# Expert weights in six DMAs per pair instead of two

**Profile.** How to read it: one execution, slowest core, us unless ns; L and a number is a source line. 1 busy time by engine, 2 the same in 40 slices (tenths; PEclk the granted TensorE clock), 3 DMA queues, 4 the chain that set the end, 5 groups by cost and what they waited for, 6 DMA issues and landing times.

```text
span 1938.9 us, 31864 instructions
## 1 busy us (share of the span) xinstructions
PE 1720.1 (89%) x10213; PEld 1363.0 (70%) x10213; DVE 1172.9 (60%) x2637; ACT 824.2 (43%) x2215; POOL 579.8 (30%) x460
## 2 busy tenths in 40 slices
PE   5899999999999999999999999999999977777776
PEld 4687878787878778777777878787878864333332
DVE  3556666667666766676767676767676654233332
ACT  2454544545455454545454445454545531111111
POOL 1133333333333333333333333333333321222222
PEclk9999999999999999999999999999999997888888
DMA  7300101010000000000000000000000046899985
GB/s 236 130 19 20 32 16 32 18 34 22 25 23 23 23 23 23 23 23 23 23 23 23 23 23 23 23 23 23 23 19 15 16 127 226 283 311 302 296 279 133
DMA packets 43297, 146.09 MB, mean 75 GB/s; under 512 B 5930, under 2 KB 11332, under 8 KB 36100
## 3 DMA queue, kind: packets, MB, share of 16 engines
q1 hardware_dynamic: 36004, 127.63, 20.1%
q0 software_dynamic: 7264, 18.09, 4.0%
HBM read 121.16 MB, written 24.54 MB: 75 GB/s over the span
## 4 chain that ended last, share of the span: by engine, by line
PE 55%; DMA 14%; DVE 14%; issue 9%; ACT 5%; DVEq 0%; POOL 0%; POOLq 0%; SPq 0%; ACTq 0%
PE bank L1149 42%; DMA out_rows<-ysum,si 13%; PE bank L1100 6%; DVE probTl L811 4%; ACT prob L671 3%; DVE negmax L801 2%; DVE xs L795 2%; ACT probTh L678 2%; PE bank L1141 1%; PE bank L1047 1%; DVE st L785 1%; DMA f_q<-in_wquery 1%; PE bank L1277 1%; DVE qpTl L900 1%; PE bank L1167 1%
## 5 line engine op out<-in xcount | busy, mean ns | idle before, releaser
L602 POOL TENSOR_TENSOR prob<-prob,rinv 112x1500 f32<-112x1500 f32 x128 | 344.3, 2690 | 775.4 <-DVE rinv L806 775.4
L671 ACT ACTIVATE prob<-bank,negmax 112x375 f32<-112x375 f32 x512 | 290.9, 573 | 366.1 <-DVE negmax L801 365.6
L801 DVE TENSOR_REDUCE negmax<-bank 112x1 f32<-112x375 f32 x512 | 263.3, 543 | 256.2 <-PE bank L1149 250.1
L678 ACT CAST probTh<-bank 125x448 fp32r<-125x448 f32 x384 | 205.1, 534 | 316.2 <-PE bank L1100 314.7
L1100 PEld LDWEIGHTS bank<-ident,prob 112*125 112x125 f32 x1536 | 221.0, 188 | 111.8 <-DVE probTl L811 100.9
L1100 PE MATMUL bank<-ident,prob 112*125 112x112 f32 x1536 | 234.3, 275 | 72.5 <-DVE probTl L811 72.5
L811 DVE TENSOR_TENSOR probTl<-bank,probTh 125x448 fp32r<-125x448 f32 x384 | 232.4, 618 | 60.6 <-ACT probTh L678 59.2
L1149 PE MATMUL bank<-w_oh,ctxTh 128*112 128x512 f32 x512 | 219.6, 429 | 2.1 <-DVE ctxTl L817 2.1
L1149 PE MATMUL bank<-w_ol,ctxTh 128*112 128x512 f32 x512 | 205.1, 401 | 0.0
L1149 PE MATMUL bank<-w_oh,ctxTl 128*112 128x512 f32 x512 | 204.7, 400 | 0.0
L1149 PE MATMUL bank<-kvTh,qpTh 128*112 128x376 f32 x512 | 188.0, 367 | 8.6 <-ACT prob L671 6.9
(11 more groups left out here) (142 smaller groups left out, 3135.7 us busy)
## 6 DMA issues: line engine op xcount, KB each, us to landing
w13s<-in_w SPq DMA_DIRECT2D x32, 1536.0 KB, 8.0
w2s<-in_w SPq DMA_DIRECT2D x32, 768.0 KB, 10.1
f_q<-in_wquery SPq DMA_DIRECT2D x16, 544.0 KB, 5.5
n_rows<-n2w SPq DMA_DIRECT2D x32, 252.0 KB, 2.4
xs<-in_x SPq DMA_DIRECT2D x32, 224.0 KB, 2.7
x<-in_x SPq DMA_DIRECT2D x32, 224.0 KB, 2.6
out_rows<-x SPq DMA_DIRECT2D x32, 224.0 KB, 2.3
kvin<-in_ctx SPq DMA_DIRECT2D x32, 187.5 KB
```

What stands on the lines that cost most here:

```text
L602: nc.gpsimd.tensor_tensor(prob[n % PB][:, :, :], prob[n % PB][:, :, :], rinv[:, n % 2, :].rearrange("s (h l) -> s h l", l=1).broadcast_to( ...
L671: nc.scalar.activation(prob[n % PB][:, j, :], banks[bank][0:S, 0:L], ACT.Exp, bias=negmax[:, n % 2, j:j + 1], accum_out=rsum[:, n % 2, j:j ...
L678: nc.scalar.copy(probTh[:, j, :], banks[bank][0:LP, 0:QT]).then_inc(prob_upper, 1)
L801: nc.vector.tensor_reduce(negmax[:, n % 2, j:j + 1], banks[bank][0:S, 0:L], AX.X, ALU.max, negate=True).then_inc(max_done, 1)
```

**Starting point.**

| | before |
|---|---|
| median of 3 runs | 1934.91 us |
| lowest and highest run | 1932.67 and 1942.44 us |
| span of the profiled execution | 1938.9 us |
| PE busy | 1720.1 us, 89% |
| DVE busy | 1172.9 us, 60% |
| ACT busy | 824.2 us, 43% |
| POOL busy | 579.8 us, 30% |
| DMA traffic | 146.09 MB, mean 75 GB/s |
| share of the chain that ended last: TensorE, DMA, VectorE | 55%, 14%, 14% |

**Reference program.**

```python
x = x + xattn(layernorm(x), ctx, Wq, w_kc_q, w_kc_kv, W_qr, W_kr, Wo)
# feed-forward part, T = 3584 tokens, E = 64 experts, K = 8, C = 64, D = 512, F = 192
probs = softmax(n2 @ router_w.T)
wts, idx = top_k(probs, 8)
wts = wts / sum(wts)
xg = zeros((E, C, D)).at[e_s, pos_c].add(where(valid, n2[tok_s], 0))
h = silu(einsum("ecd,efd->ecf", xg, w1)) * einsum("ecd,efd->ecf", xg, v1)
y = einsum("ecf,efd->ecd", h, w2)
x = x + zeros((T, D)).at[tok_s].add(y[e_s, pos_c] * where(valid, w_s, 0))
```

**Patch.** The load of w13s, one DMA with rows of 12288 bytes per partition, becomes four DMAs: one for each expert of the pair and each half of the four chunks of D, with rows of 3072 bytes. The load of w2s, one DMA with rows of 8192 bytes on 96 partitions, becomes two, one for each expert, with rows of 4096 bytes. Each expert of a buffer has its own semaphore, and TensorE waits for both experts where it waited for one load. The bytes and their places are the same.

```diff
@@ -424,8 +414,8 @@
         upto_done = sem("upto_done")
         row_step = sem("row_step")
         idx_done = sem("idx_done")
-        w13_in = [sem(f"w13_in{i}") for i in range(RING)]
-        w2_in = [sem(f"w2_in{i}") for i in range(RING)]
+        w13_in = [sem(f"w13_in{i}") for i in range(2 * RING)]
+        w2_in = [sem(f"w2_in{i}") for i in range(2 * RING)]
         gi_made = sem("gi_made")
         xg_in = [sem(f"xg_in{i}") for i in range(RING)]
         ones_made = sem("ones_made")
@@ -530,8 +520,11 @@
             group("last", NG - 1, False)
 
             def load_experts(p, k):
-                sp.dma_start(w13s[k][:, :, :, :], w13[p]).then_inc(w13_in[k], 16)
-                sp.dma_start(w2s[k][:, :, :, :], w2[p]).then_inc(w2_in[k], 16)
+                for c in range(0, DCH, 2):
+                    for a in range(2):
+                        sp.dma_start(w13s[k][:, a, c:c + 2, :], w13[p, :, a, c:c + 2, :]).then_inc(w13_in[2 * k + a], 16)
+                for a in range(2):
+                    sp.dma_start(w2s[k][:, a, :, :], w2[p, :, a, :, :]).then_inc(w2_in[2 * k + a], 16)
 
             bank, n = plan.use("last", 0, "qp", HP - 1, 1)
             sp.wait_ge(ready[bank], n + 1)
@@ -1270,7 +1263,8 @@
                     bank = UP + u
                     pe.wait_ge(free[bank], placed[bank] + up_before(it, k))
                     pe.wait_ge(free[GTR + u], placed[GTR + u] + same(it, k) + 1)
-                    pe.wait_ge(w13_in[k], it * 16 + 16)
+                    for a in range(2):
+                        pe.wait_ge(w13_in[2 * k + a], it * 32 + 32)
                     for c in range(DCH):
                         for a in range(2):
                             h = slice(a * CAP, (a + 1) * CAP)
@@ -1283,7 +1277,8 @@
                     pe.wait_ge(free[bank], placed[bank] + same(it, k) + 1)
                     bank = DOWN + u
                     pe.wait_ge(free[bank], placed[bank] + same(it, k))
-                    pe.wait_ge(w2_in[k % RING], (it + k // RING) * 16 + 16)
+                    for a in range(2):
+                        pe.wait_ge(w2_in[2 * (k % RING) + a], (it + k // RING) * 16 + 16)
                     for c in range(2):
                         for a in range(2):
                             h = slice(a * CAP, (a + 1) * CAP)
```

**After the run.** The edit cost 0.81% of the run time.

| | before | after |
|---|---|---|
| median | 1939.18 us (7 runs) | 1952.85 us (7 runs) |
| lowest and highest | 1932.67 and 1942.76 us | 1947.01 and 1964.20 us |
| ratio, 95% interval | | 1.0081 [1.0049, 1.0113] |
| span of the profiled execution | 1938.9 us | 1950.5 us |

The kernel is slower by 0.8%, about 14 us; 1917 us were forecast. Attention did not change: the last store of n_rows is issued at 1598.2 us before and at 1599.0 us after. From the first gather to the issue of the last scatter-add it is 314.4 us before (1616.76 to 1931.15) and 325.3 us after (1617.58 to 1942.87), so the stage of the experts holds 10.9 of the 11.6 us between the two spans.

What follows compares the result with a forecast made beforehand. Chained scatter-adds bound the experts' stage, then engine capacity would: 0.55 us saved on about 28 pairs, 15 us, plus a few from earlier gathers, together 18 us, giving 1917 us, 8 times in 10 between 1892 and 1937.

Steps and rivals of the forecast that it cites:

- What bounds the stage: Experts' stage: chained scatter-adds into out_rows bound each pair, 9.87 us, 9.04 of them transfer; afterwards the engines' capacity would.
- the capacity of the DMA engines: Experts' stage after the change: engines, already busy 92.4%, would hold each pair instead of the scatter-adds, at 9.45 us.
- The price of the short rows: Weight loads of the experts: short rows and more DMAs cost some 3% of the load, making it 7.2 us per pair.
- the forecast's own sum: Engine time per pair of experts after the change: 7.2 + 2.24 = 9.45 us, saving 0.55 us per pair.
- Turns by packet: DMA engines alternate weights and gather/scatter queues packet by packet; 14 packets cost 8.3 us before, about 4.3 us after.
- The way to the other side: No turns by packet: scatters keep 9 us, added DMAs and rows lengthen loads 0.4 us per pair, 1947 us; slower 0.10.

**Why the prediction was wrong.**

**What bounds the stage: right for the kernel before, not for the one after.** The forecast took the scatter-adds into out_rows for the chain that sets the end of the experts' stage, and contention with the weight loads for half of each one's time. So it was: a scatter-add took 9.0 us beside loads and 4.73 us without. After the change the scatter-adds were to land so early that the capacity of the DMA engines would hold a pair in their place. The engines did fill up, and they are never idle; but the chain that ended last still goes from scatter-add to scatter-add, and one took 9.6 us.

**The price of the short rows: the step that failed.** The forecast read 21.0 GB/s per DMA engine for rows of 2560 and 4352 bytes from the loads at the start of attention, and priced the shortened weight loads at 7.2 us per pair of experts, 3% more than before, and the whole pair at 9.45 us. Measured were 17.3 GB/s, which makes 8.5 us of load per pair (0.833 x 260 us for 60.05 MB, at 2.36 MB a pair), a quarter more than before, and a pair every 10.35 us against 10.04 us before. With 8.5 in place of 7.2 us the forecast's own sum gives 10.7 us, near the 10.65 us at which the late pairs follow each other. The loads at the start of attention fill all 128 partitions; w2 fills 96. With w2 written to 128 partitions too, short rows moved at 23.3 GB/s per engine and long ones at 24.1: there the 3% held.

**The main cause.** Loads of w2 into 96 partitions are slow, about 230 to 270 GB/s with nothing else in flight, where w13 into 128 gets 360 to 380, and with short rows the slow kind no longer runs by itself. Before, a pair's w13 had mostly gone through when its w2 began: both were in flight together, with the gathers and scatter-adds quiet, 11% of the time. With short rows it is 54% of the time, and the two together then move at 252 GB/s, w2's pace: the loads alone fell from 352 to 261 GB/s, the engines were never idle, and gathers and scatter-adds landed later. That the slow w2 is what turned the gain into a loss is shown by the same kernels with w2 written to 128 partitions, the same bytes, with TensorE reading other elements of them: there the six DMAs with short rows took 1903.85 us and the two with long rows 1919.01 us, a gain of 0.84%, where with w2 on 96 partitions they lose 0.81%. Neither the number of DMAs nor a cost per row explains it: six DMAs with long rows over all partitions ran at 0.9972 of the kernel before, and two DMAs with rows half as long as those of the change, twice as many, at about 1.002 in one run. That the loss comes by way of the mixture is read from the traces; no run changed the mixture alone.

**Turns by packet: without footing.** The forecast saw that an engine passed 426 rows of weights and 364 of gathers and scatter-adds, nearly as many, and inferred that it takes the two queues in turn, row by row, so that the 14 rows of a scatter-add would wait for 14 short ones of the weights, 4.3 us in all. The counts cannot show turns: they follow from what a pair loads, 256 rows of weights to 224 of the other queue before and 800 to 224 after (signals of completion counted), and 20343 to 5600 were measured after. And a scatter-add alone has 9 rows per engine; the other five are the gather's. The DMA view of the kernel before from 1925 to 1945 us, with two scatter-adds and nothing else, has 288 packets, 9 per engine for each:

```profile
q0 software_dynamic: 288, 0.52, 20.2%
...
out_rows<-ysum,si POOLq DMA_INDIRECT x2, 4.8
```

By the packet records, with no loads the first row of a scatter-add moved 2.1 us after its issue and all its rows passed in 2.3 us. Beside loads these were 5.2 and 3.6 us before and 6.3 and 2.5 us after (medians from 1650 to 1840 us). So the short rows did take 1.1 us off the passing, and the longer wait ahead of the first row took it back. With w2 on 128 partitions the wait was 4.9 us with long rows and 4.8 with short, the passing 3.5 and 2.8, and a scatter-add took 8.9 and 7.7 us: a gain of 1.2 us and not of half. What sets the wait ahead of the first row was not found.

**The way to the other side: right in direction, wrong in cause.** The forecast's slower case, 1947 us, had scatter-adds that keep their 9 us while added DMAs and rows lengthen the load by 0.4 us per pair. The time lay beyond it, and the load grew by 1.7 us per pair (6.8 to 8.5), but not through added DMAs or rows as such.

**What stays open.** Short rows set the mixture off in two DMAs as well as in six. Over the whole kernel they cost between nothing and 0.3% in two DMAs, in runs that scatter widely; in the one profiled execution of each, the stage of the experts took 314.4 us before, 325.3 with six DMAs of short rows and 328.2 with two, so what the order of the six DMAs adds, if anything, was not separated. Why long rows keep w13 and w2 apart is only argued: in the changed kernel, where weights were in flight over 99% of the time, the mixture grew from 31% to 95% of the time within 160 us, and in the kernel before, which was 8 to 24% of the time without them once the pairs were under way, it stayed low.

**What to carry to other kernels.**

Before a DMA is cut up, look at each kind of load alone in flight, by the GB/s of short slices of the profile: a rate that was read from loads of one shape does not price another, and the partitions that a load fills can weigh more than the length of its rows. A slow kind does little harm while it runs by itself at the end; what makes it overlap with the fast kind spreads its rate over both. Here the better repair would be at w2's 96 partitions, not at the rows; no run here shows a kernel that fills 128 with w2 and also multiplies by its elements in their order.

**What the runs showed of the hardware.**

The rate of a load, alone in flight, went by the partitions it fills: 378 GB/s for w13 over 128 partitions, 252 for w2 over 96, 217 for w13 cut into blocks of 32 neighbouring partitions, 192 for w2 in blocks of 48; and for w13 cut into DMAs of 32 partitions again, but every fourth of 128, 373. So it is not how many a DMA fills but where they lie.

The Trainium skill, in "SBUF — State Buffer", section "Door 1: The DMA port swizzle (why `[64,N]` ≈ `[32,N]`)", says that DMAs reach the partitions through 16 ports, that partitions 0 to 31 and 0 to 63 alike lie behind only 8 of them, and that 8 ports give about 218 GB/s. The 217 GB/s of the blocks of 32 agree. Of 96 partitions, by that page, 64 share 8 ports, so two thirds of the bytes pass through these; an estimate from this and the measured 217 is 326 GB/s for the whole load. The trace has 252, well below, and the 192 of the blocks of 48 are also below the 217 of 8 ports: the ports give the direction here, and not the size.

Length of rows costs little here when all loads fill 128 partitions: rows of 3072 bytes moved at 388 GB/s with only weights in flight and rows of 12288 and 6144 bytes at 382; over the whole stretch, gathers and scatter-adds included, at 23.3 and 24.1 GB/s per engine.

Beside a busy queue of weights, a scatter-add lost most of its time ahead of its first row: in the kernel before 5.2 us passed until then, against 2.1 us without loads, and 3.6 against 2.3 us from its first row to its last. The Trainium skill, in "DMA: Bandwidth & Descriptors", section "Queues, rings and completion order", says that an engine drains a whole packet, typically of 9 to 17 descriptors, from one queue before it changes to another; no run here shows whether the turns are by row or by packet.
